# A layer of convolution and gated experts: own convolution output stored with four quads innermost, transposes into temporaries, images turned into place by the scaling

## The chip, the cores and the metric

The kernel runs on the 8 cores of one Trainium2 chip. Each core owns 32 of 256 images for the layer's output. The time is the device time in microseconds (us) of the slowest core. Engine names in the profile: PE is TensorE (PEld its weight loads), DVE is VectorE, ACT is ScalarE, POOL is GpSimd, SP is SyncE.

## What is computed

```python
def conv(x, P, lam, gamma, beta):          # x: (256, 128, 32, 32)
    y = einsum('bchw,ckh->bckw', x, P)     # per channel, over the rows h
    y = lam[0] * y
    y = where(y >= 0, y, 0.2 * y)
    mean = mean(y, axis=(0, 2, 3)); var = mean(y**2, axis=(0, 2, 3)) - mean**2
    return gamma * (y - mean) * rsqrt(var + 1e-5) + beta

x = x + conv(layernorm_over_channels(x), P, lam, gamma, beta)
t = tokens(x)                              # (256, 1024, 128)
t = t + ffn(layernorm(t), gate_w, gate_b, weight1, weight2)
return from_tokens(t)
# ffn: logits = x gate_w + gate_b; softmax over the 1024 tokens for each of 64 experts;
# each expert pools its 8 best tokens, runs one hidden layer of 512 (gelu),
# and its output goes back to these tokens, weighted.
```

All data is float32. The mean and the variance of the batch norm go over all 256 images, so every core convolves all of them and takes statistics; it keeps the convolution's output of its own 32 alone.

## The kernel before

**First stage (to about 755 us).** The images come in 16 chunks of 16 (`GB`), in `arena_g` (two chunks, `chunk_at`) and for a part in `arena_w` (`xin`). A unit is four images; there are 64. VectorE takes the statistics over channels (L864), ScalarE and VectorE and GpSimd work out the reciprocal root, and the three engines share the unit's 32 normalisations (L719 ScalarE 13, L882 VectorE 2, L1054 GpSimd 17). TensorE convolves a chunk in 8 steps (`convolve(m)`, `m` from 0 to 127, L497); a step covers four quads of four channels each, and fills one half of PSUM (four banks, `w` from 0 to 3). A step may begin when the step two before it has been evicted.

ScalarE evicts with the leaky ReLU (`evict(m)`). Of even steps it evicts all four quads for VectorE; of odd steps three, and the fourth by itself with a sum (L695 or L692), then its squares (`square(m)`, L709 or L706). VectorE takes `bn_stats` of each quad (`finish(m)`, L893). On ScalarE the order is written out by hand: for each unit `evict` and `square` of an odd step, half of the normalisations, `evict` and `square` of an even step, the next root, the other half.

For steps 0 to 111 an eviction goes to a buffer `ev` in `arena_w`. The last two chunks (`own(g)`, steps 112 to 127) are the core's own images. Their evictions write into the chunk itself in place of the normalised input, four instructions for the four `w` (L682). Within an image of 1024 elements the place of an output is `q*32 + a*8 + k`: quad `q` of 32, `a` (the `w` of the eviction) of 4, `k` of 8. A partition holds `j*32 + ` row, with `j` the channel within the quad. The instruction thus writes runs of eight elements.

**Second stage (about 755 to 975 us).** It runs over the 32 own images in 16 pairs, in a software pipeline (`run_phase2`, `step2`), with each engine's order written by hand. For an image `n = 2*q + b`:

- `turn_y` (VectorE, L932): a stream transpose, which transposes within 32 by 32 blocks, moves the channels' quads onto the partitions. It reads `y_of(n)` (place `n` of `arena_g`) and writes `slot(n)`, which is place `n - 1`, or `spare` for image 0. So the images move down by one place. Both sides step by 32 elements (128 bytes) from one element to the next.
- `scaled_y` (ScalarE, L752): the batch norm's scale and bias in place, 1024 dense elements.
- `add` (GpSimd, L1104): a DMA that adds the image's `own_x` onto the slot.
- `turn_x1` (TensorE, L540), `copy_x1` (ScalarE, L759) and `stats` (VectorE, L942); then `rstd` (GpSimd, L1094 and L1097), which sets `r_ready`.
- Then the gate: `logits` (L547), their scaling (VectorE, L958, waits for `r_ready` of both images), transposes (L561), the 8 greatest (L970), `exp` (ScalarE, L774), `match_replace` (L952), a subtraction (GpSimd, L1110), the pooling matmuls (L573) and small copies (L778 writes two columns of each of the 64 experts in `pooled`).

VectorE's order within a step is: L952, L958, `turn_y(p+2, 0)`, `stats(p+1, 0)`, `turn_y(p+2, 1)`, L970 with two small ones, `stats(p+1, 1)`, L981, L984. ScalarE's is: `copy_x1(p+1, 0)`, `scaled_y(p+2, 0)`, `copy_x1(p+1, 1)`, `scaled_y(p+2, 1)`, `exp`, small ones. GpSimd's is: L1110, `add(p+2, 0)`, `rstd(p+1, 0)`, `add(p+2, 1)`, `rstd(p+1, 1)`. The first pair's transposes stand ahead of the batch norm's final sums.

**After that** come the experts' layers (loads of the weights), and the weighted outputs are added onto the slots and stored.

Of the kernel before, what the change touches and what calls it, by code (L numbers as in the profile page):

```python
# [14 lines left out]
HW = 1024  # L15
S = 32
WQ = 4
# [41 lines left out]
def own(g):  # L59
    return g >= CHUNKS - OWN_CHUNKS  # L60


def dve_quads(m):

    return QG - m % 2
# [22 lines left out]
def wait_for(eng, semaphore, count):  # L88

    if count > 0:  # L90
        eng.wait_ge(semaphore, count)


def metaformer_program(nc, own_x, own_tiles, rest_tiles, conv_p, lam, gamma, beta, gate_w, gate_b,
# [4 lines left out]
    with ExitStack() as ctx:  # L99
# [113 lines left out]

        def slot(n):

            return spare if n == 0 else arena_g[:, (n - 1) * HW:n * HW]

        def y_of(n):
            return arena_g[:, n * HW:(n + 1) * HW]


        def unit(a):
            return arena_w[:, a:a + EG * HID]
# [99 lines left out]
        out_here = sem("out_here")  # L323
        block = ctx.enter_context(nc.Block())

        def quad_y(g, w, q, count):

            return chunk_at[g % 2].rearrange("p b (q a k) -> p a q b k", k=KW, a=WQ)[:, w, q:q + count, :, :]

        def quad_all(g, q):  # L330

            return chunk_at[g % 2].rearrange("p b (q a k) -> p q a b k", k=KW, a=WQ)[:, q, :, :, :]

        def quad_dense(g, q):

            return chunk_at[g % 2].rearrange("p b (q a k) -> p q b a k", k=KW, a=WQ)[:, q, :, :, :]

        def evicted(m):

            return ev[m % 2].rearrange("p (w f) -> p w f", w=WQ)  # L340
# [323 lines left out]
        def _(act):  # L664
# [82 lines left out]
            def step2(p, first, early, mid, late, later, last_):  # L747
                def scaled_y(q, b):

                    wait_for(act, ty_ready, 2 * q + b + 1)  # L750
                    here = slot(2 * q + b)
                    act.activation(here, here, ACT.Identity, bias=bn_b, scale=bn_a).then_inc(t_ready, 1)  # L752

                def copy_x1(q, b):
                    wait_for(act, tx_ready, 2 * q + b + 1)

                    wait_for(act, pool_ready, q - 3)
                    wait_for(act, tx_stats, 2 * (q - 3))
                    act.activation(x1t[q % 4, b].rearrange("p k c -> p (k c)"), psx[b], ACT.Copy).then_inc(tx_copied, 1)  # L759

                if early:
                    copy_x1(p + 1, 0)
                if first:
                    scaled_y(p + 2, 0)
                if early:
                    copy_x1(p + 1, 1)
                if first:
                    scaled_y(p + 2, 1)
                if mid:

                    wait_for(act, nb_ready, p + 1)
                    wait_for(act, m_ready, p)
                    wait_for(act, inv_ready, p)
                    act.activation(ex, pslt, ACT.Exp, bias=small[:, 1:2], accum_out=small[:, 2:3]).then_inc(e_done, 1)  # L774
                    act.activation(ex8, mx8, ACT.Exp, bias=small[:, 1:2]).then_inc(e8_done, 1)
                if last_:
                    wait_for(act, pt_ready, p - 2)
                    act.activation(pooled[:, :, 2 * (p - 3):2 * (p - 3) + 2].rearrange("p e b -> p b e"),  # L778
                                   banks(1, 1)[:, 0:P].rearrange("p (b e) -> p b e", b=2), ACT.Copy).then_inc(pt_taken, 1)
                if later:  # L780

                    wait_for(act, pool_ready, p - 1)
                    wait_for(act, inv_ready, p - 1)
                    wait_for(act, pt_ready, p - 2)
                    act.activation(pl_raw, psy[:, 0:P], ACT.Identity, scale=inv[:, p - 2:p - 1],
                                   accum_out=pl_sum[:, 0:1]).then_inc(pl_step, 1)
                    wait_for(act, pl_step, 2 * p - 3)
                    act.activation(pl_sum[:, 1:2], pl_sum[:, 0:1], ACT.Identity, scale=-1.0 / P).then_inc(pl_step, 1)
                    wait_for(act, pl_step, 2 * p - 2)
                    act.activation(pl, pl_raw, ACT.Identity, bias=pl_sum[:, 1:2]).then_inc(pl_done, 1)  # L790
# [42 lines left out]
        def _(dve):  # L833
# [52 lines left out]
            def finish(m):  # L886
                g, t = divmod(m, GROUPS)
                wait_for(dve, v_done, m + 1)
                wait_for(dve, f_acc, 3 * (g - 1))
                wait_for(dve, f_sq, 2 * (g - 1))  # L890
                for b in range(dve_quads(m)):
                    src = quad_dense(g, t * QG + b) if own(g) else evicted(m)[:, :, b * COLS:(b + 1) * COLS]
                    dve.bn_stats(y_st[g % 2][:, t, b, :, :].rearrange("p h t -> p (h t)"), src).then_inc(y_dve, 1)  # L893

            stats(0, 0)
            stats(0, 1)
# [31 lines left out]
            def turn_y(q, b):  # L928

                n = 2 * q + b  # L930
                wait_for(dve, ty_ready, n)
                dve.transpose(slot(n).rearrange("p (s a k) -> p a k s", a=WQ, k=KW),  # L932
                              y_of(n).rearrange("p (q a k) -> p a k q", k=KW, a=WQ)).then_inc(ty_ready, 1)

            def step2(p, first, early, mid, late, later, last_):
                def stats(q, b):
# [228 lines left out]
```

## Time and profile before

| | before |
|---|---|
| median of 3 runs | 1165.41 us (1163.93 to 1168.93) |
| span of the profiled execution, slowest core (6) | 1159.7 us |
| spans of the eight cores | 1147.4 to 1159.7 us |
| busy: TensorE matmuls | 640.2 us |
| busy: VectorE | 907.6 us |
| busy: ScalarE | 762.3 us |
| busy: GpSimd | 740.5 us |
| stream transposes (L932), 31 of 32 | 65.0 us, 2098 ns each |
| scalings (L752), 31 of 32 | 38.5 us, 1241 ns each |
| evictions of own chunks (L682), 64 | 29.4 us |
| `bn_stats` of own chunks (L893), 56 | 34.5 us, 675 ns each |

The span goes from the first to the last instruction of the core; the time of a run has some 6 us more around it. Busy shares are means over stages in which different engines are full, so a stretch has to be read by itself.

### The profile page before, as it was taken

To read this page: it belongs to the slowest core of one execution; us is meant where nothing else is said; L and a number is where in the kernel's file an instruction comes from. 1 tells how busy PE (TensorE), PEld (TensorE's weight loads), DVE (VectorE), ACT (ScalarE), POOL (GpSimd) and SP (SyncE) were. 2 spreads that over 40 slices of the span, in tenths; PEclk is the share of its full clock that TensorE was granted. 3 is DMA by queue.
4 is the path that set the end of the run, shared out by engine and by line. 5 is a ranking of instruction groups with operands and counts; after the bars stand their busy time and mean duration, and the time that the engine had idled before them with its cause. 6 is when DMAs were issued, how large, how long until landed. Compare 5 with 4: busy or idle time off the path is not lost.

```text
span 1159.7 us, 48958 instructions; the slowest of 8 cores (1147.4 to 1159.7 us)
## 1 busy us (share of the span) xinstructions
PE 640.2 (55%) x19593; PEld 485.2 (42%) x19593; DVE 907.6 (78%) x2084; ACT 762.3 (66%) x1560; POOL 740.5 (64%) x1745
## 2 busy tenths in 40 slices
PE   0055555556545645554544556646778676766373
PEld 0044444444433434433433344445677674433221
DVE  4789999999999989888889797649999983111084
ACT  2489999999999989878879799625556552100010
POOL 3699988998898888778788788036666662000000
PEclk9999998555555555555555555658889999888698
DMA  8955484375376376274353640045766656999999
GB/s 226 318 193 212 149 288 177 136 282 202 118 270 218 115 256 215 82 259 180 149 221 127 240 150 5 4 73 113 137 135 128 129 129 222 322 317 322 290 330 340
DMA packets 70126, 225.50 MB, mean 194 GB/s; under 512 B 4300, under 2 KB 8268, under 8 KB 69772
## 3 DMA queue, kind: packets, MB, share of 16 engines
q1 hardware_dynamic: 58156, 187.77, 46.5%
q0 software_dynamic: 4608, 16.78, 8.9%
q10 hardware_dynamic: 7136, 17.83, 4.3%
q8 instruction: 155, 2.54, 0.9%
q14 instruction: 71, 0.58, 0.2%
HBM read 196.15 MB, written 26.08 MB: 192 GB/s over the span
## 4 chain that ended last, share of the span: by engine, by line
POOL 31%; issue 21%; PE 15%; DVE 11%; DMA 11%; ACT 7%; ACTq 1%; SPq 1%; DVEq 0%; POOLq 0%
POOL arena_g L1054 23%; PE ps L497 9%; DMA arena_w<-weight 6%; ACT arena_g L719 3%; DVE arena_g L932 3%; DMA arena_g<-rest_tiles 3%; PE ps L658 2%; DVE arena_w L942 1%; DVE arena_s L864 1%; DVE arena_g L1020 1%; DVE arena_w L970 1%; ACT arena_w L685 1%; POOL arena_w L1097 1%; ACTq L805 1%; DVE arena_w L952 1%
## 5 line engine op out<-in xcount | busy, mean ns | idle before, releaser
L497 PE MATMUL ps<-arena_g,arena_w 32*32 32x128 f32 x16384 | 376.9, 409 | 320.5 <-issue 260.1
L497 PEld LDWEIGHTS ps<-arena_g,arena_w 32*32 32x32 f32 x16384 | 289.6, 135 | 407.5 <-issue 379.9
L1054 POOL TENSOR_SCALAR arena_g<-arena_g,arena_s 128x128 f32<-128x128 f32 x538 | 239.7, 466 | 4.1 <-POOL arena_s L1046 4.1
L1054 POOL TENSOR_SCALAR arena_g<-arena_w,arena_s 128x128 f32<-128x128 f32 x538 | 237.2, 461 | 7.5 <-POOL arena_s L1046 7.5
L893 DVE BATCH_NORM_STATS2 arena_s<-arena_w 128x6 f32<-128x512 f32 x392 | 240.0, 671 | 0.2 <-issue 0.2
L685 ACT ACTIVATE arena_w<-ps 128x2048 f32<-128x2048 f32 x112 | 185.0, 1652 | 60.8 <-PE ps L497 58.0
L864 DVE BATCH_NORM_STATS2 arena_s<-arena_w 128x6 f32<-128x256 f32 x512 | 169.8, 408 | 11.6 <-DMA arena_w<-rest_tiles 11.6
L864 DVE BATCH_NORM_STATS2 arena_s<-arena_g 128x6 f32<-128x256 f32 x512 | 169.6, 407 | 8.8 <-DMA arena_g<-rest_tiles 8.8
L719 ACT ACTIVATE arena_g<-arena_w,arena_s 128x128 f32<-128x128 f32 x418 | 167.8, 486 | 10.5 <-POOL arena_s L1046 10.4
L719 ACT ACTIVATE arena_g<-arena_g,arena_s 128x128 f32<-128x128 f32 x418 | 167.9, 485 | 7.4 <-POOL arena_s L1046 7.4
L813 ACT ACTIVATE arena_s<-ps 128x512 f32<-128x512 f32 x16 | 9.6, 598 | 87.1 <-PE ps L614 87.1
L1016 DVE COPY arena_w<-ps 128x128 f32<-128x128 f32 x16 | 4.7, 291 | 78.5 <-PE ps L634 76.4
L932 DVE STREAM_TRANSPOSE arena_g<-arena_g 128x1024 f32<-128x1024 f32 x31 | 65.0, 2098 | 0.1
L759 ACT ACTIVATE arena_w<-ps 128x1024 f32<-128x1024 f32 x32 | 32.7, 1022 | 45.4 <-PE ps L540 45.1
L1104 POOL DMA_DIRECT2D arena_g<-own_x x31 | 28.7, 926 | 52.4 <-ACT arena_g L752 40.5
L872 DVE RECIPROCAL arena_s<-arena_s 128x32 f32<-128x32 f32 x64 | 22.3, 349 | 49.2 <-ACT arena_s L668 48.3
L752 ACT ACTIVATE arena_g<-arena_g,bn 128x1024 f32<-128x1024 f32 x31 | 38.5, 1241 | 33.4 <-DVE arena_g L932 33.4
L540 PE MATMUL ps<-ident,arena_g 128*128 128x128 f32 x248 | 41.9, 325 | 30.7 <-DMA arena_g<-own_x 20.4
L1097 POOL TENSOR_TENSOR arena_w<-arena_w,neg_half 128x8 f32<-128x8 f32 x32 | 53.3, 1667 | 4.7
L942 DVE BATCH_NORM_STATS2 arena_w<-arena_w 128x6 f32<-128x256 f32 x128 | 45.4, 421 | 11.1 <-ACT arena_w L759 10.8
L658 PE MATMUL ps<-arena_w 64*128 64x512 f32 x128 | 33.9, 652 | 28.1 <-ACT arena_w L827 22.4
L540 PEld LDWEIGHTS ps<-ident,arena_g 128*128 128x128 f32 x248 | 35.6, 171 | 33.0 <-issue 32.7
(130 smaller groups left out, 1012.2 us busy)
## 6 DMA issues: line engine op xcount, KB each, us to landing
arena_g<-rest_tiles SPq DMA_DIRECT2D x28, 2048.0 KB, 14.8
arena_w<-rest_tiles SPq DMA_DIRECT2D x27, 2048.0 KB, 9.3
arena_w<-weight SPq DMA_DIRECT2D x32, 1024.0 KB, 13.1
arena_g<-own_x POOLq DMA_DIRECT2D x31, 512.0 KB, 5.6
out<-arena_g ACTq DMA_DIRECT2D x31, 512.0 KB, 11.3
arena_w<-own_tiles SPq DMA_DIRECT2D x4, 2048.0 KB, 8.7
arena_g<-own_tiles SPq DMA_DIRECT2D x4, 2048.0 KB, 12.1
m_scratch<-arena_w SPq DMA_DIRECT2D x16, 512.0 KB, 2.6
```

Source lines behind the costliest of these rows:

```text
L497: last = pe.matmul(half[S * j:S * j + S, w * 512 + b * COLS:w * 512 + (b + 1) * COLS], pw[rows, j * QUADS + q, :], z[g % 2][rows, :, :, (4 ...
L540: last = pe.transpose(psx[b][:, k, :], slot(2 * q + b)[:, k * P:k * P + P], ident[:, :])
L658: last = pe.matmul(sum_of(2 * p + b)[:, h * 512:h * 512 + 512], oe[p % 2][b * E:b * E + E, :], m4[p % M_RING][b * E:b * E + E, h * 512:h * ...
L685: act.activation(evicted(m)[:, :, 0:cut_at], half[:, :, 0:cut_at], ACT.Prelu, alpha=NEG_SLOPE).then_inc(v_done, 1)
L719: last = act.activation(home(n)[:, k, :, :], raw(n)[:, k, :, :], ACT.Identity, bias=ln_nmr[i][:, s:s + 1], scale=ln_r[i][:, s:s + 1])
L752: act.activation(here, here, ACT.Identity, bias=bn_b, scale=bn_a).then_inc(t_ready, 1)
L864: last = dve.bn_stats(st[:, s:s + 2, :].rearrange("p k t -> p (k t)"), raw(GI * u + b)[:, k:k + 2, :, :].rearrange("p k q j -> p q j k"))
L893: dve.bn_stats(y_st[g % 2][:, t, b, :, :].rearrange("p h t -> p (h t)"), src).then_inc(y_dve, 1)
L932: dve.transpose(slot(n).rearrange("p (s a k) -> p a k s", a=WQ, k=KW), y_of(n).rearrange("p (q a k) -> p a k q", k=KW, a=WQ)).then_inc(ty_ ...
L942: last = dve.bn_stats(st[:, k:k + 2, :].rearrange("p k t -> p (k t)"), place[:, k:k + 2, :].rearrange("p k c -> p c k"))
L1054: last = pool.tensor_scalar(home(n)[:, k, :, :], raw(n)[:, k, :, :], ln_r[i][:, s:s + 1], ln_nmr[i][:, s:s + 1], ALU.mult, ALU.add)
L1097: pool.tensor_tensor(r2[q % 3].rearrange("p (k b) -> p b k", b=2)[:, b, :], var2[:, b, :], neg_half[:, 0:8], ALU.pow).then_inc(r_ready, 1)
```

## The change

Three things change.

- **Layout of the own convolution's output.** An image of 1024 elements is now ordered `t*128 + a*32 + k*4 + i`: step `t` of 8, `a` of 4, `k` of 8, and the four quads `i` of a step innermost. `own_quads` and `own_dense` are views of it, and `quad_y` and `quad_all` are built on them. The evictions L682 and L692 so write single elements at a step of four (16 bytes), and the squares L706 read so. VectorE's `bn_stats` of own chunks take two quads in one instruction over half of the images each, so that the even and the odd elements of the stream are one quad each; a third quad is taken by itself. Their number and size stay.
- **Transposes.** `turn_y` reads runs of four elements at a step of 128 and writes dense rows into one of two temporaries, `turned[b]` (`spare`, and 1024 elements at `rows_at` in `arena_w`). It waits for the scaling of the image two before (`t_ready`), which reads the temporary, in place of the transpose before.
- **Scaling.** `scaled_y` reads the temporary in dense order and writes `slot(n)`, element by element at a step of 32 (128 bytes). `slot(n)` is now place `n` of `arena_g`, and `y_of` is gone.

```diff
--- before.py
+++ after.py
@@ -213,11 +213,9 @@
 
         def slot(n):
 
-            return spare if n == 0 else arena_g[:, (n - 1) * HW:n * HW]
-
-        def y_of(n):
             return arena_g[:, n * HW:(n + 1) * HW]
 
+        turned = [spare, arena_w[:, rows_at:rows_at + HW]]
 
         def unit(a):
             return arena_w[:, a:a + EG * HID]
@@ -323,17 +321,21 @@
         out_here = sem("out_here")
         block = ctx.enter_context(nc.Block())
 
+        def own_quads(g, t):
+
+            return chunk_at[g % 2].rearrange("p b (t a k i) -> p t a i b k", t=GROUPS, a=WQ, k=KW)[:, t, :, :, :, :]
+
+        def own_dense(g, t):
+
+            return chunk_at[g % 2].rearrange("p b (t f i) -> p t b f i", t=GROUPS, i=QG)[:, t, :, :, :]
+
         def quad_y(g, w, q, count):
 
-            return chunk_at[g % 2].rearrange("p b (q a k) -> p a q b k", k=KW, a=WQ)[:, w, q:q + count, :, :]
+            return own_quads(g, q // QG)[:, w, 0:count, :, :]
 
         def quad_all(g, q):
 
-            return chunk_at[g % 2].rearrange("p b (q a k) -> p q a b k", k=KW, a=WQ)[:, q, :, :, :]
-
-        def quad_dense(g, q):
-
-            return chunk_at[g % 2].rearrange("p b (q a k) -> p q b a k", k=KW, a=WQ)[:, q, :, :, :]
+            return own_quads(g, q // QG)[:, :, q % QG, :, :]
 
         def evicted(m):
 
@@ -748,8 +750,9 @@
                 def scaled_y(q, b):
 
                     wait_for(act, ty_ready, 2 * q + b + 1)
-                    here = slot(2 * q + b)
-                    act.activation(here, here, ACT.Identity, bias=bn_b, scale=bn_a).then_inc(t_ready, 1)
+                    act.activation(slot(2 * q + b).rearrange("p (s w) -> p w s", s=S),
+                                   turned[b].rearrange("p (w s) -> p w s", s=S),
+                                   ACT.Identity, bias=bn_b, scale=bn_a).then_inc(t_ready, 1)
 
                 def copy_x1(q, b):
                     wait_for(act, tx_ready, 2 * q + b + 1)
@@ -888,9 +891,20 @@
                 wait_for(dve, v_done, m + 1)
                 wait_for(dve, f_acc, 3 * (g - 1))
                 wait_for(dve, f_sq, 2 * (g - 1))
-                for b in range(dve_quads(m)):
-                    src = quad_dense(g, t * QG + b) if own(g) else evicted(m)[:, :, b * COLS:(b + 1) * COLS]
-                    dve.bn_stats(y_st[g % 2][:, t, b, :, :].rearrange("p h t -> p (h t)"), src).then_inc(y_dve, 1)
+                count = dve_quads(m)
+                if own(g):
+                    for b in range(0, count - 1, 2):
+                        for h in range(2):
+                            here = slice(h * GB // 2, (h + 1) * GB // 2)
+                            dve.bn_stats(y_st[g % 2][:, t, b:b + 2, h, :],
+                                         own_dense(g, t)[:, here, :, b:b + 2]).then_inc(y_dve, 1)
+                    if count % 2:
+                        dve.bn_stats(y_st[g % 2][:, t, count - 1, :, :].rearrange("p h t -> p (h t)"),
+                                     own_dense(g, t)[:, :, :, count - 1]).then_inc(y_dve, 1)
+                else:
+                    for b in range(count):
+                        dve.bn_stats(y_st[g % 2][:, t, b, :, :].rearrange("p h t -> p (h t)"),
+                                     evicted(m)[:, :, b * COLS:(b + 1) * COLS]).then_inc(y_dve, 1)
 
             stats(0, 0)
             stats(0, 1)
@@ -928,9 +942,9 @@
             def turn_y(q, b):
 
                 n = 2 * q + b
-                wait_for(dve, ty_ready, n)
-                dve.transpose(slot(n).rearrange("p (s a k) -> p a k s", a=WQ, k=KW),
-                              y_of(n).rearrange("p (q a k) -> p a k q", k=KW, a=WQ)).then_inc(ty_ready, 1)
+                wait_for(dve, t_ready, n - 1)
+                dve.transpose(turned[b].rearrange("p (f s) -> p f s", s=S),
+                              slot(n).rearrange("p (t f i) -> p f t i", t=GROUPS, i=QG)).then_inc(ty_ready, 1)
 
             def step2(p, first, early, mid, late, later, last_):
                 def stats(q, b):
```

## Rows read from the trace of the kernel before

**Rows 1.** Stretches: us; PE, PEld, DVE, ACT, POOL busy us (instructions); PEclk; DMA share; GB/s.
```profile
685.00:722.00 37.00, 19.87 (x858) 14.93 (x840) 31.84 (x76) 36.29 (x94) 33.98 (x90) 0.50 0.22 87
722.00:755.00 33.00, 20.77 (x1024) 16.67 (x1024) 20.95 (x32) 22.16 (x55) 2.92 (x12) 0.60 0.02 4
800.00:950.00 150.00, 112.98 (x1581) 101.81 (x1576) 146.99 (x253) 86.41 (x148) 100.52 (x89) 0.89 0.66 134
```
**Rows 2.** Timeline of VectorE, second stage: start us, duration us, instruction, idle before.
```profile
853.76 2.09 DVE L932 STREAM_TRANSPOSE arena_g<-arena_g 128x1024 f32<-128x1024 f32 x1
...
857.07 2.10 DVE L932 STREAM_TRANSPOSE arena_g<-arena_g 128x1024 f32<-128x1024 f32 x1
...
864.62 1.23 DVE L958 TENSOR_TENSOR arena_w<-ps,arena_w 128x1024 f32<-128x1024 f32 x1
865.77 2.07 DVE L932 STREAM_TRANSPOSE arena_g<-arena_g 128x1024 f32<-128x1024 f32 x1
```
**Rows 3.** Timeline of ScalarE, the same period.
```profile
855.95 1.24 ACT L752 ACTIVATE arena_g<-arena_g,bn 128x1024 f32<-128x1024 f32 x1 [1.43 <-DVE arena_g L932]
857.10 1.00 ACT L759 ACTIVATE arena_w<-ps 128x1024 f32<-128x1024 f32 x1
859.26 1.24 ACT L752 ACTIVATE arena_g<-arena_g,bn 128x1024 f32<-128x1024 f32 x1 [1.16 <-DVE arena_g L932]
```
**Rows 4.** Timeline of GpSimd, the same period.
```profile
857.73 0.93 POOL L1104 DMA_DIRECT2D arena_g<-own_x  x1 [2.55 <-ACT arena_g L752]
...
859.06 1.67 POOL L1097 TENSOR_TENSOR arena_w<-arena_w,neg_half 128x8 f32<-128x8 f32 x1
861.05 0.93 POOL L1104 DMA_DIRECT2D arena_g<-own_x  x1 [0.32 <-issue]
...
862.78 1.67 POOL L1097 TENSOR_TENSOR arena_w<-arena_w,neg_half 128x8 f32<-128x8 f32 x1
```
**Rows 5.** Timeline of ScalarE, end of the first stage.
```profile
721.27 1.60 ACT L682 ACTIVATE arena_g<-ps 128x384 f32<-128x384 f32 x4
...
725.36 2.06 ACT L682 ACTIVATE arena_g<-ps 128x512 f32<-128x512 f32 x4 [1.09 <-PE ps L497]
728.24 1.64 ACT L682 ACTIVATE arena_g<-ps 128x384 f32<-128x384 f32 x4 [0.82 <-PE ps L497]
729.74 0.63 ACT L692 ACTIVATE arena_g<-ps 128x512 f32<-128x512 f32 x1
...
731.25 2.06 ACT L682 ACTIVATE arena_g<-ps 128x512 f32<-128x512 f32 x4
...
752.23 0.19 ACT L706 ACTIVATION_READ_ACCUMULATOR arena_w<-arena_g 128x1 f32 x1
```
**Rows 6.** Timeline of GpSimd, its last normalisations.
```profile
714.45 7.50 POOL L1054 TENSOR_SCALAR arena_g<-arena_g,arena_s 128x128 f32<-128x128 f32 x17 [0.24 <-POOL arena_s L1046]
```
**Rows 7.** Groups by form: line, operation, shapes, count, busy us, mean ns, idle before.
```profile
L719 ACT ACTIVATE arena_g<-arena_g,arena_s 128x128 f32<-128x128 f32 x418 | 167.9, 485 | 7.4 <-POOL arena_s L1046 7.4
...
L759 ACT ACTIVATE arena_w<-ps 128x1024 f32<-128x1024 f32 x32 | 32.7, 1022 | 45.4 <-PE ps L540 45.1 <-DVE arena_w L942 0.3
...
L682 ACT ACTIVATE arena_g<-ps 128x512 f32<-128x512 f32 x32 | 16.4, 595 | 2.7 <-PE ps L497 2.6
...
L682 ACT ACTIVATE arena_g<-ps 128x384 f32<-128x384 f32 x32 | 13.0, 496 | 5.2 <-PE ps L497 3.6 <-DVE arena_s L893 1.7
...
L778 ACT ACTIVATE pooled<-ps 128x128 f32<-128x128 f32 x16 | 6.1, 382 | 8.1 <-PE ps L580 8.1
...
L741 ACT ACTIVATE gwt<-ps 128x64 f32<-128x64 f32 x1 | 0.2, 197 | 0.0
```
**Rows 8.** Each source line's own durations, ns: min/median/max.
```profile
L864 DVE BATCH_NORM_STATS2 arena_s<-arena_g x512: 368/408/428, 37.1 to 706.7; 128x6 f32<-128x256 f32 x171
...
L942 DVE BATCH_NORM_STATS2 arena_w<-arena_w x128: 376/417/470, 772.0 to 956.8; 128x6 f32<-128x256 f32 x128
```
**Rows 9.** Page, DMA issues: engine, count, KB each, median us to landing.
```profile
arena_g<-own_x POOLq DMA_DIRECT2D x31, 512.0 KB, 5.6
```

## The prediction

> **What bounds the kernel now.** I read the table of stretches first, then one period of the second stage on each engine, then the end of the first stage. The change touches two places: the last 16 of the 128 convolution steps (the core's own two chunks, from 685 to 755 us), and the 32 stream transposes with their scalings (753 to 943 us).
>
> In the second stage VectorE is the bound: busy 147.0 of 150 us, with ScalarE at 86 and GpSimd at 101 [rows 1]. One period is 12.01 us, from the transpose at 853.76 to the same one at 865.77, and a pair's two transposes take 2.1 us each of it, where a dense pass over as many elements (L958) takes 1.23 [rows 2]. On ScalarE the first scaling starts 2.19 us after the first transpose, the copy of x1 stands between the scalings, and the second scaling waits for the second transpose [rows 3]. GpSimd issues an accumulating DMA behind each scaling and works out a reciprocal root behind each DMA issue; the last root ends at 864.45, just as VectorE comes to L958 at 864.62 [rows 4, 2].
>
> At the end of the first stage it is another engine. From 685 to 722 ScalarE is busy 36.29 of 37 us, VectorE 31.8 [rows 1]: whatever ScalarE gets there is paid. GpSimd's last normalisations end at 721.95, ScalarE is through with its own when it begins the eviction at 721.27, so ScalarE's slack against GpSimd is 0.6 us [rows 5, 6]. From 725.36 to 752.42 stand the last eight evictions with their squares, four pairs in 27.06 us, with idle time on ScalarE before most of them (1.09 and 0.82 us before the first two) [rows 5].
>
> **The change, part by part.** *Transposes.* Both sides of the transpose now step 128 bytes from element to element; afterwards it reads runs of four elements and writes dense rows. The trace has no dense stream transpose. The bounds are a dense pass, 1.23 us, and no change, 2.1 us [rows 2]. I take 1.23, since the 2.05 ns per element of now has no other visible reason than the steps: VectorE saves 0.87 us each, 1.74 a pair.
>
> *Scalings.* ScalarE reads rows and writes single elements 128 bytes apart. One instruction before already writes so: L778, which puts 128 elements of PSUM into `pooled` at a step of 32 elements, takes 382 ns. Dense copies out of PSUM take 197 ns for 64 elements (L741) and 1022 for 1024 (L759), so 0.86 ns per element, and 252 ns for 128; L778 pays 130 ns more, 1.0 ns per element [rows 7]. A scaling of 1024 then goes from 1.24 to 2.26 us. Below: L719 reads and writes pairs of elements 64 bytes apart at 485 ns for 128, and the scaling's own 1240 ns less 896 elements at 0.86 is 470, so a pair per step costs next to nothing [rows 7, 3]. The scaling doesn't write pairs, so L778 is the nearest row.
>
> *Evictions of own chunks.* They wrote runs of eight elements; now each element stands 16 bytes from the one before. Their bounds are the same two rows: nothing (L719), or 1.0 ns per element (L778). No row has a step of 16 bytes with single elements. I take L778 again, because it writes one element at a time and L719 two. Four instructions of 512 get 0.51 us each (595 ns now), four of 384 get 0.38 (496 ns now), and the last quad of odd steps 0.51 [rows 7]: 2.05 us for an even step, 2.05 for an odd one. The square of the last quad (eight times) reads at 16 bytes: 0 to 0.51 us each, taken as 0, by VectorE's reads at a step of 512 bytes (L942, 417 ns against 408 for L864) [rows 8].
>
> Here a rule speaks against the change. L942 alternates between two far places with each element and pays 9 ns in 408 [rows 8]; L778's writes pay 130 ns in 252 [rows 7]. The Trainium skill (SBUF — State Buffer, section Door 1: The DMA port swizzle, its note on cachelines) says that SBUF has 16-byte cachelines, that accesses need at least two hits on a line for full bandwidth, and that each crossing is penalised. By it both new write patterns of ScalarE, one float32 per line, would pay, as L778 does; the sum would be the 1185.2 of below; by L942, if ScalarE were like it, it would be the 1142.8 of the first rival. The rule is only half borne out here.
>
> *Statistics on VectorE.* As many instructions of 512 elements as before, reading pairs or singles of a run of four: taken as 0 by L942; if the 28 of the last eight steps paid 0.5 us each, VectorE's 20.95 us from 722 to 755 [rows 1] would be 35, still within ScalarE's new 37 (next part), hence hidden. *Waits.* A transpose now waits for the scaling of two images earlier instead of the transpose before; that scaling (855.95, 1.24 long) ended 8.6 us before the next period's transpose (865.77), so nothing [rows 2, 3]. Behind the waiting transpose VectorE's statistics and maxima would queue, and TensorE for them. No image is shifted by a place any more; nothing depends on that.
>
> **Where it falls.** First stage, up to the last normalisation: four even and three odd own evictions stand on ScalarE ahead of it, 7 x 2.05 = 14.4 us, less the slack of 0.6: +13.8 [rows 5, 6]. Then the eviction at 721.27 with its square, which took 1.50 + 1.51 us and ended at 724.28, ends 2.05 later, at 726.3 where the next eviction started at 725.36: +1.0. Then four pairs, each back to back on ScalarE: even 2.06 + 2.05, odd 1.50 + 1.54 (729.74 less 728.24 by four instructions), last quad with its square 1.51 + 0.51 (729.74 to 731.25): 9.17 us, four times 36.7 against 27.06: +9.6. Together **+24.4**. TensorE's matmuls lie under it.
>
> Filling the second stage: one scaling ahead of the first transfer, +1.0. The first pair of transposes lies under the batch norm's sums, so nothing is gained there.
>
> Second stage: VectorE's sum falls to 12.01 - 1.74 = 10.27 us. What is late next is a chain over three engines. From the start of the first transpose: 1.32 (2.19 less 0.87) to the scaling; 1.15 + 1.02 to the copy; 1.0 to the second scaling; 2.26 to its end: 6.75. Then 0.55 to the DMA issue (859.26 + 1.24 to 861.05), 3.0 to the end of the root (857.73 to 860.73, the undisturbed one), 1.32 to the next transpose (864.45 to 865.77): **11.6 us** [rows 2 to 4]. The first root ends at 3.6 + 0.5 + 3.0 = 7.1, within 7.3, and doesn't add. The first transfer is issued at 3.6 + 0.5 = 4.1, takes 5.6 us to land [rows 9], and TensorE turns its image at the period's end: covered, with 1.9 us to spare. Fourteen periods have transposes: 14 x 0.4 = **-5.6**.
>
> Sum: +24.4 + 1.0 - 5.6 = **+19.8 us**. The profiled execution has a span of 1159.7 us and the median is 1165.4; the 5.7 us around the span stay. So 1165.4 + 19.8 = **1185.2**.
>
> **Rivals.**
> *Single writes cost ScalarE nothing* (the side of faster). L719's pairs speak for it, L778 against. Then the first stage is unchanged, and the period is the larger of VectorE's 10.27 and the GpSimd chain 1.32 + 1.24 + 0.55 + 3.0 + 3.0 + 1.32 = 10.4: 14 x 1.6 = -22.6, **1142.8**. With x ns per element the total is about 42x - 23, so it is faster below some 0.55 ns.
> *Only the 128-byte step costs*, the 16-byte step doesn't, as for a conflict between places rather than lines: +1.0 - 5.6, **1160.8**.
> *The transposes stay at 2.1 us*, since they are as slow by nature with four-byte elements: the chain is 11.6 + 0.87 = 12.5, 14 x 0.48 = +6.7 in place of -5.6: **1197.5**. No dense transpose in the trace speaks against it. The Trainium skill (Vector Engine (DVE) Microarchitecture Reference, section 3.8 The reshape front-end and per-opcode configuration) has the transpose sustain one element per cycle and lane; no row here shows that.
> *Half the price on the 16-byte step*: +12 + 1 - 5.6, 1173.
>
> **How the numbers follow.** Forecast 0.58 (its term of 1.0 ns may be 0.8 to 1.1, and the squares may add 3.5: 1178 to 1190), slow transposes 0.10, half the price 0.07, only 128 bytes 0.13, nothing 0.12. A measurement of this kernel can tell about 0.5% (5.8 us) from no change. Faster: 0.12, and 0.04 of the 128-byte case; same: 0.09 of that case and 0.05 of others near zero; slower: the rest, 0.70. The range leaves out the case of nothing and the far end of slow transposes: 1157 to 1199.
>
> **What would show it.** L682 at 512 elements near 1.1 us where it took 0.6, ScalarE without idle time from 685 to the end of the evictions, the last eviction ending some 24 us later; L932 near 1.2 us; L752 (its new place) near 2.26; a period of 11.6 us with the chain of waits going over ScalarE and GpSimd and VectorE idle for over 1 us. It would be wrong if L682 stays at 0.6, if L932 stays at 2.1, or if ScalarE's longer evictions fall into idle time that I take for busy.

## The result, and the profile after

| | before | changed |
|---|---|---|
| median | 1166.73 us | 1183.88 us |
| ratio, 95% interval | | 1.0161, 1.014 to 1.0183 |
| span of the profiled execution | 1159.7 us | 1182.0 us |
| VectorE busy | 907.6 us | 886.8 us |
| ScalarE busy | 762.3 us | 812.9 us |

The change made the kernel slower by 1.6%, some 19 us. The kernel before was timed again beside each group of runs: it took 1166.7 us beside the change, 1167.9 beside the first four experiments below, and 1162.9 beside the last three. So kernels of different groups are compared by their ratios to it, and not by their times.

The groups by form of the changed kernel come first (busy us, mean ns; the lines have moved: L753 is the scaling, L946 the transpose, L684 the own eviction, L694 the last quad, L708 its square, L902 the statistics of a single quad):

```profile
L753 ACT ACTIVATE arena_g<-arena_w,bn 128x1024 f32<-128x1024 f32 x32 | 70.0, 2192 | 13.0 <-DVE bn L1017 8.3 <-DVE arena_w L946 4.7
...
L946 DVE STREAM_TRANSPOSE arena_w<-arena_g 128x1024 f32<-128x1024 f32 x32 | 39.3, 1232 | 2.5 <-ACT arena_g L753 2.4 <-DVE arena_s L902 0.2
...
L684 ACT ACTIVATE arena_g<-ps 128x512 f32<-128x512 f32 x32 | 29.2, 1083 | 0.0
...
L684 ACT ACTIVATE arena_g<-ps 128x384 f32<-128x384 f32 x32 | 23.1, 910 | 0.0
...
L694 ACT ACTIVATE arena_g<-ps 128x512 f32<-128x512 f32 x8 | 9.1, 1140 | 0.0
L708 ACT ACTIVATE arena_w<-arena_g 128x512 f32<-128x512 f32 x8 | 9.0, 1130 | 0.8
...
L902 DVE BATCH_NORM_STATS2 arena_s<-arena_g 128x6 f32<-128x512 f32 x8 | 8.5, 1069 | 0.0
```

The transpose takes 1232 ns where it took 2098, the scaling 2192 where it took 1241 [rows 2, 3]. The own eviction takes 1083 ns for 512 elements and 910 for 384, against 595 and 496 [rows 7]. The single statistic takes 1069 against 675. The square takes 1130 against 630, by its line in the kernel before:

```profile
L706 ACT ACTIVATE arena_w<-arena_g 128x512 f32<-128x512 f32 x8 | 5.0, 630 | 0.7
```

The stretches of the end of the first stage, and 150 us of the second (us; PE, PEld, DVE, ACT, POOL busy; clock; DMA share; GB/s):

```profile
685.00:728.00 43.00, 18.85 (x825) 14.10 (x815) 30.92 (x72) 42.72 (x83) 33.17 (x88) 0.50 0.18 72
728.00:773.00 45.00, 22.48 (x1024) 17.18 (x1024) 25.62 (x37) 42.12 (x65) 3.08 (x12) 0.50 0.01 3
820.00:970.00 150.00, 111.83 (x1573) 100.50 (x1573) 129.81 (x254) 103.36 (x147) 102.31 (x91) 0.91 0.67 138
```

ScalarE is full in both parts of the first stage's end: 42.72 of 43 us and 42.12 of 45, its last eviction and square ending at 770.59, where it had idle time in the second part before [rows 1]. In the second stage VectorE went from 147 busy us of 150 to 130, and nothing else is full: ScalarE 103, GpSimd 102.

The last evictions on ScalarE's timeline (start, duration), which answer to rows 5:

```profile
731.80 2.81 ACT L684 ACTIVATE arena_g<-ps 128x384 f32<-128x384 f32 x4
...
736.70 6.39 ACT L684 ACTIVATE arena_g<-ps 128x512 f32<-128x512 f32 x8
742.79 1.16 ACT L694 ACTIVATE arena_g<-ps 128x512 f32<-128x512 f32 x1
...
745.17 6.42 ACT L684 ACTIVATE arena_g<-ps 128x512 f32<-128x512 f32 x8
```

A pair of steps takes 8.47 us (736.70 to 745.17), eight evictions 6.09 of it, back to back. The own eviction ahead of the last eight starts at 731.80, where it started at 721.27.

One period of the second stage on ScalarE and on GpSimd, which answer to rows 3 and 4 (the transpose of this period starts at 871.67, the next at 883.01, the one after at 894.98):

```profile
873.00 2.22 ACT L753 ACTIVATE arena_g<-arena_w,bn 128x1024 f32<-128x1024 f32 x1 [0.96 <-DVE arena_w L946]
875.02 1.05 ACT L762 ACTIVATE arena_w<-ps 128x1024 f32<-128x1024 f32 x1
875.98 2.18 ACT L753 ACTIVATE arena_g<-arena_w,bn 128x1024 f32<-128x1024 f32 x1
...
884.06 1.03 ACT L762 ACTIVATE arena_w<-ps 128x1024 f32<-128x1024 f32 x1 [3.46 <-PE ps L542]
884.98 2.20 ACT L753 ACTIVATE arena_g<-arena_w,bn 128x1024 f32<-128x1024 f32 x1
```

```profile
875.76 0.93 POOL L1118 DMA_DIRECT2D arena_g<-own_x  x1 [3.07 <-ACT arena_g L753]
...
877.09 1.67 POOL L1111 TENSOR_TENSOR arena_w<-arena_w,neg_half 128x8 f32<-128x8 f32 x1
878.72 0.92 POOL L1118 DMA_DIRECT2D arena_g<-own_x  x1
...
880.03 1.67 POOL L1111 TENSOR_TENSOR arena_w<-arena_w,neg_half 128x8 f32<-128x8 f32 x1
```

From 871.67 the predicted chain is to be seen piece by piece: scaling at 873.00, copy at 875.02, second scaling at 875.98, second DMA issue at 878.72, root from 880.03 to 881.70, next transpose at 883.01. That is 11.34 us. GpSimd's first root, behind the first scaling and its DMA issue, ends at 878.76, just as the second issue starts: two chains end here together, and by these rows a shorter second scaling alone would bring this period little. The next period takes 11.97, and the chain of waits shows why (start, us, what):

```profile
873.00 2.23 ACT arena_g L753
875.76 6.89 DMA arena_g<-own_x
882.79 1.08 PE ps L542 x8
...
884.98 2.21 ACT arena_g L753
```

The scaling at 873.00 is followed by its transfer, and TensorE gets the image 6.89 us after the transfer's issue. TensorE's transposes, a copy, and the next scaling at 884.98 follow: a loop of 11.98 us over the transfer.

A table of stages makes the sum. Each number is a mean over all eight cores, worked out from the first and last starts of the lines: (a) from the start of the last eviction that isn't of own chunks to the first stream transpose, (b) from there to the first scaling of logits (L958 before), (c) from the first to the last of these (15 periods), (d) from there to the end of the kernel.

| us | a | b | c | d | ratio to before |
|---|---|---|---|---|---|
| before | 73.2 | 27.1 | 178.8 | 200.1 | |
| changed | 90.9 | 27.9 | 176.3 | 204.4 | 1.0161 |
| old layout, rows and scatter | 73.8 | 28.8 | 184.8 | 204.3 | 1.0100 |
| layout alone | 91.0 | 26.9 | 173.5 | 205.4 | 1.0119 |
| pairs | 91.0 | 26.3 | 162.9 | 205.3 | 1.0037 |
| old layout, pairs | 73.3 | 27.0 | 176.7 | 203.9 | 1.0009 |
| pairs everywhere | 73.3 | 26.2 | 163.4 | 203.4 | 0.9858 |
| changed, half transfers | 91.0 | 26.2 | 174.2 | 202.1 | 1.0125 |
| changed, quads first | 75.1 | 28.0 | 175.5 | 202.9 | 1.0011 |

So the change costs 17.7 us in (a) and 0.8 in (b), and gives back 2.5 in (c), +16.0 together. (The second stage gains more in "layout alone", 5.3 us, and most with pairs, 15.9.) Part (d) is loads of weights and stores; it lies between 202 and 205 us in all kernels but the one before, whose trace is of another session, and I can't tell whether its 200 is more than that.

### The profile page after: what moved, and what is told of

It is laid out like the page before. It is cut to its first block, busy times and chain, and to the rows that moved or that the text cites. A ratio compares the mean times of both kernels' runs of the same rounds, so it can differ in the third digit from the quotient of the medians.

```text
span 1182.0 us, 48957 instructions; the slowest of 8 cores (1168.9 to 1182.0 us)
## 1 busy us (share of the span) xinstructions
PE 634.9 (54%) x19593; PEld 481.5 (41%) x19593; DVE 886.8 (75%) x2084; ACT 812.9 (69%) x1560; POOL 739.4 (63%) x1745
## 4 chain that ended last, share of the span: by engine, by line
issue 24%; POOL 19%; PE 19%; ACT 15%; DMA 14%; DVE 5%; ACTq 1%; SPq 1%; DVEq 0%; POOLq 0%
PE ps L499 13%; POOL arena_g L1068 12%; DMA arena_w<-weight 7%; ACT arena_g L721 5%; DMA arena_g<-own_x 4%; ACT arena_g L753 3%; ACT arena_g L684 3%; DMA arena_g<-rest_tiles 3%; POOL arena_w L1111 2%; PE ps L660 2%; ACT arena_w L687 1%; PE ps L542 1%; DVE arena_s L867 1%; DVE arena_g L1034 1%; ACTq L808 1%
## 5 line engine op out<-in xcount | busy, mean ns | idle before, releaser
L1068 POOL TENSOR_SCALAR arena_g<-arena_g,arena_s 128x128 f32<-128x128 f32 x538 | 237.0, 467 | 4.1 <-POOL arena_s L1060 4.1
L753 ACT ACTIVATE arena_g<-arena_w,bn 128x1024 f32<-128x1024 f32 x32 | 70.0, 2192 | 13.0 <-DVE bn L1017 8.3
L1034 DVE TENSOR_TENSOR arena_g<-ps,arena_g 128x1024 f32<-128x1024 f32 x32 | 37.4, 1218 | 25.2 <-PE ps L660 25.2
L1050 POOL TENSOR_SCALAR arena_s<-arena_s 128x32 f32<-128x32 f32 x64 | 16.6, 260 | 60.4 <-DVE arena_s L875 56.4
```

The source lines that it names most:

```text
L753: act.activation(slot(2 * q + b).rearrange("p (s w) -> p w s", s=S), turned[b].rearrange("p (w s) -> p w s", s=S), ACT.Identity, bias=bn_b ...
L1034: dve.tensor_tensor(slot(n), banks(2 * (n % 4), 2), slot(n), ALU.add).then_inc(added, 1)
L1068: last = pool.tensor_scalar(home(n)[:, k, :, :], raw(n)[:, k, :, :], ln_r[i][:, s:s + 1], ln_nmr[i][:, s:s + 1], ALU.mult, ALU.add)
```

## The experiments

**Old layout, rows and scatter.** Evictions and statistics stay as before; only `turn_y`, `scaled_y` and the places of the images change, the last two as in the changed kernel. The transpose's edit:

```diff
-                dve.transpose(slot(n).rearrange("p (s a k) -> p a k s", a=WQ, k=KW),
-                              y_of(n).rearrange("p (q a k) -> p a k q", k=KW, a=WQ)).then_inc(ty_ready, 1)
+                dve.transpose(turned[b].rearrange("p (f s) -> p f s", s=S),
+                              slot(n).rearrange("p (q f) -> p f q", q=QUADS)).then_inc(ty_ready, 1)
```

> The own chunks keep the layout, evictions and statistics of before; the transposes read at a step of 128 bytes as before, but write dense rows into the two temporaries, and the scaling scatters as in the changed kernel. Theory (single writes 16 bytes apart on ScalarE are the whole cost of the first stage, and of a transpose only the write side costs): the evictions end as early as before, L682 at 595 ns; the transpose takes 1.23 us; the period of the second stage is 11.9 us as in the changed kernel; 1164 to 1168 us, no change against before. Rival A (the transpose needs dense reads as well): it stays between 1.6 and 2.1 us, the period grows to 12.3, 1171 to 1174 us. Rival B (the first stage's 18 us come from something else than the layout): 1183.

Ratio 1.0100 (1.0054 to 1.0146), 1178.2 us. Its groups:

```profile
L931 DVE STREAM_TRANSPOSE arena_w<-arena_g 128x1024 f32<-128x1024 f32 x32 | 63.0, 1973 | 2.5 <-ACT arena_g L749 2.4 <-DVE arena_s L892 0.2
...
L680 ACT ACTIVATE arena_g<-ps 128x512 f32<-128x512 f32 x32 | 16.4, 592 | 4.3 <-PE ps L495 3.6 <-DVE arena_s L892 0.8
```

Part (a) is back at 73.8, so the layout of the own output is all of the first stage's cost. But the theory that only the write side of a transpose costs has fallen: dense rows written and single elements read at 128 bytes give 1973 ns, where both sides dense give 1232. Part (c) is 6.0 us longer than before, 12.3 us a period, as rival A had it. The time is 4 us above rival A's range, and the rest of the miss stands in (b) and (d), which are 1.7 and 4.2 us longer than before.

**Layout alone.** The new layout with the old manner of transposing and scaling: the transpose writes into the slot one place lower, and the scaling is dense and in place. The transpose's edit:

```diff
-                dve.transpose(turned[b].rearrange("p (f s) -> p f s", s=S),
-                              slot(n).rearrange("p (t f i) -> p f t i", t=GROUPS, i=QG)).then_inc(ty_ready, 1)
+                dve.transpose(slot(n).rearrange("p (s f) -> p f s", s=S),
+                              y_of(n).rearrange("p (t f i) -> p f t i", t=GROUPS, i=QG)).then_inc(ty_ready, 1)
```

> The new layout, evictions and statistics alone; the transposes read runs of four, write at a step of 128 bytes into the slot one place lower, and the scaling is dense and in place, as before. Theory (write side of the transpose costs): transposes at 2.1 us, scaling 1.24, period 12.0 as before, evictions as in the changed kernel: before plus 18, 1183 to 1186 us. Rival A (the read side costs): transposes at 1.2 us without any scattered scaling, period 10.4, 1162 to 1165 us.

Ratio 1.0119 (1.0085 to 1.0154), 1181.4 us, with 91.0 us in part (a). The transpose, now with dense reads and single writes:

```profile
L947 DVE STREAM_TRANSPOSE arena_g<-arena_g 128x1024 f32<-128x1024 f32 x31 | 61.1, 1972 | 0.1
```

Either side alone, at a step of 128 bytes, holds the transpose near 1.97 us; both together cost 2.10. The change needed both of its halves to make it 1.23: the layout for the reads, the temporary for the writes.

But the second half didn't pay for itself. Part (c) is 173.5 us here (172.4 to 174.4 on the eight cores) and 176.3 in the changed kernel (174.8 to 177.4), against 178.8 before. VectorE is still full here (busy 97.98 us from 820 to 920), and 28 transposes shorter by 0.13 us make 3.5 of the 5.3 us; the rest is open. Transposes of 1.23 us, bought with scattered scalings, bring less.

**Pairs.** The temporary holds two blocks' elements side by side. The transpose writes at a step of 8 bytes, the scaling writes pairs.

```diff
-                dve.transpose(turned[b].rearrange("p (f s) -> p f s", s=S),
-                              slot(n).rearrange("p (t f i) -> p f t i", t=GROUPS, i=QG)).then_inc(ty_ready, 1)
+                dve.transpose(turned[b].rearrange("p (w s j) -> p w j s", s=S, j=2),
+                              slot(n).rearrange("p (t w j i) -> p w j t i", t=GROUPS, j=2, i=QG)).then_inc(ty_ready, 1)
...
-                    act.activation(slot(2 * q + b).rearrange("p (s w) -> p w s", s=S),
-                                   turned[b].rearrange("p (w s) -> p w s", s=S),
+                    act.activation(slot(2 * q + b).rearrange("p (s w j) -> p w s j", s=S, j=2),
+                                   turned[b].rearrange("p (w s j) -> p w s j", s=S, j=2),
```

> The changed kernel, but the temporary keeps two neighbouring blocks' elements side by side: the transpose writes single elements at a step of 8 bytes, and the scaling writes pairs of elements at a step of 128 bytes. Theory (a price is paid where an instruction touches each 16-byte line once; two touches are free, as L719 has it): transpose 1.23 us, scaling 1.24, VectorE is the bound again at 10.3 to 10.4 us a period; 1183.9 less 14 x 1.5, so 1161 to 1165 us. Rival (any step other than one element costs): transpose at 2.1, scaling at 1.7 or more, slower than the changed kernel.

Ratio 1.0037 (1.001 to 1.0063), 1171.0 us. The two groups:

```profile
L753 ACT ACTIVATE arena_g<-arena_w,bn 128x1024 f32<-128x1024 f32 x32 | 41.3, 1294 | 15.1 <-DVE bn L1017 8.2 <-DVE arena_w L946 6.9
...
L946 DVE STREAM_TRANSPOSE arena_w<-arena_g 128x1024 f32<-128x1024 f32 x32 | 39.8, 1246 | 1.7 <-ACT arena_g L753 1.5 <-DVE arena_s L902 0.2
```

Two touches of a line cost little, on either engine: the transpose stays at 1.25 us, the scaling falls from 2.19 to 1.29, where dense it took 1.24. Part (c) is 162.9 us, 13.4 less than in the changed kernel. The expected 14 times 1.5 us was too much. The transposes at 862.04, 872.47 and 883.13 are 10.4 and 10.7 us apart, as expected, but other periods of this kernel have a transfer of up to 7.34 us in the chain of waits, and the mean of the 15 is 10.9.

**Old layout, pairs.** Layout, evictions and statistics of the kernel before, with transposes and scalings in pairs, so the transpose reads single elements at 128 bytes. The new transpose (the scaling is that of "pairs"):

```diff
+                dve.transpose(turned[b].rearrange("p (w s j) -> p w j s", s=S, j=2),
+                              slot(n).rearrange("p (q w j) -> p w j q", q=QUADS, j=2)).then_inc(ty_ready, 1)
```

> The two before together: layout, evictions and statistics of before, transposes and scalings in pairs. Theory: nothing of the first stage's cost and a period of 10.3 to 10.4 us: 1166.7 less 14 x 1.6, so 1143 to 1147 us, below both kernels. Rival A (reads of the transpose cost where they step 128 bytes): transposes above 1.6 us, 1155 or more. Rival B (any step costs): above 1170.

Ratio 1.0009 (0.9981 to 1.0037), 1168.2 us: no change, and rival A's case. The transpose is as slow as in the first experiment, and so the second stage is VectorE's again (busy 97.98 us from 820 to 920):

```profile
L931 DVE STREAM_TRANSPOSE arena_w<-arena_g 128x1024 f32<-128x1024 f32 x32 | 63.4, 1985 | 1.7 <-ACT arena_g L749 1.5 <-DVE arena_s L892 0.2
```

**Quads first.** The changed kernel, its own evictions in another order of the same elements.

```diff
-                        here = half[:, w, 0:cut_at].rearrange("p (q b k) -> p q b k", q=count, k=KW)
-                        last = act.activation(quad_y(g, w, t * QG, count), here, ACT.Prelu, alpha=NEG_SLOPE)
+                        here = half[:, w, 0:cut_at].rearrange("p (q b k) -> p b k q", q=count, k=KW)
+                        last = act.activation(quad_y(g, w, t * QG, count).rearrange("p q b k -> p b k q"), here,
+                                              ACT.Prelu, alpha=NEG_SLOPE)
```

> The changed kernel, but L684 runs through the same elements with the quad innermost: it writes runs of four (three) elements, dense in a line, and reads PSUM at a step of 512 bytes. The last quad and its square keep their single elements. Theory (the writes to SBUF cost, reads of PSUM don't): L684 back at 0.6 and 0.5 us, and with it some 2.7 us of a pair of steps in the first stage: 1183.9 less 10 to 12, 1171 to 1175 us. Rival (the read of PSUM costs at such a step, or the price hangs on the order and not on the line): L684 at 1.0 us or more, 1183 or more.

Ratio 1.0011 (0.9996 to 1.0026), 1163.2 us where the kernel before took 1162.9: the loss is gone by the order of the loops in one instruction. I had expected two thirds of that.

```profile
L684 ACT ACTIVATE arena_g<-ps 128x512 f32<-128x512 f32 x32 | 16.2, 582 | 0.0
...
L684 ACT ACTIVATE arena_g<-ps 128x384 f32<-128x384 f32 x32 | 13.0, 494 | 5.6 <-DVE arena_s L900 5.6
...
L695 ACT ACTIVATE arena_g<-ps 128x512 f32<-128x512 f32 x8 | 8.7, 1082 | 0.0
```

The eviction is back at 582 and 494 ns with PSUM read at a step of 512 bytes. The last quad alone still takes 1082 ns. Part (a) is 75.1 us, 1.9 above before. ScalarE has idle time again: 5.6 us ahead of the evictions of three quads, all of it put down to VectorE's statistics, as 1.7 of 5.2 us were before [rows 7]. What the last quad and its square keep of their price falls partly into such time.

**Pairs everywhere.** Pairs in the temporary, and a layout `u*64 + f*2 + i` with two quads innermost, evicted one quad at a time over all four `w`, two elements to a 16-byte line (the views for the statistics follow the layout and aren't shown).

```diff
+            return chunk_at[g % 2].rearrange("p b (u a k i) -> p u i a b k", u=QUADS // 2, a=WQ, k=KW)[:, q // 2, q % 2, :, :, :]
...
-                    for w in range(WQ):
-                        here = half[:, w, 0:cut_at].rearrange("p (q b k) -> p q b k", q=count, k=KW)
-                        last = act.activation(quad_y(g, w, t * QG, count), here, ACT.Prelu, alpha=NEG_SLOPE)
+                    for b in range(count):
+                        here = half[:, :, b * COLS:(b + 1) * COLS].rearrange("p w (b k) -> p w b k", k=KW)
+                        last = act.activation(quad_all(g, t * QG + b), here, ACT.Prelu, alpha=NEG_SLOPE)
...
+                dve.transpose(turned[b].rearrange("p (w s j) -> p w j s", s=S, j=2),
+                              slot(n).rearrange("p (u w j i) -> p w j u i", u=QUADS // 2, j=2, i=2)).then_inc(ty_ready, 1)
```

> The kernel of pairs (transpose to temporary and scaling in pairs) with another layout of the own chunks, u*64 + f*2 + i: two quads innermost, 16 pairs of quads u outermost. An own eviction now takes one quad over all four w, 512 elements, and steps 8 bytes, two elements to a 16-byte line; statistics and transposes read pairs. Theory (a line touched once costs, touched twice doesn't): evictions and squares back at 0.6 us for 512, the last eviction as early as before, transposes at 1.24, scaling at 1.3, a period of 10.7: the kernel of pairs less its 18 us in the first stage, 1151 to 1156 us, below both kernels. Rival (any step beyond dense costs on ScalarE's eviction): evictions at 1.1 us, 1170.

Ratio 0.9858 (0.9835 to 0.988), 1145.5 us where the kernel before took 1162.9. It beats both kernels.

```profile
L938 DVE STREAM_TRANSPOSE arena_w<-arena_g 128x1024 f32<-128x1024 f32 x32 | 39.6, 1239 | 1.7 <-ACT arena_g L745 1.5 <-DVE arena_s L894 0.2
...
L676 ACT ACTIVATE arena_g<-ps 128x512 f32<-128x512 f32 x56 | 29.3, 607 | 8.2 <-PE ps L491 5.8 <-DVE arena_s L891 1.6 <-DVE arena_s L894 0.7
...
L894 DVE BATCH_NORM_STATS2 arena_s<-arena_g 128x6 f32<-128x512 f32 x8 | 5.4, 675 | 0.0
L700 ACT ACTIVATE arena_w<-arena_g 128x512 f32<-128x512 f32 x8 | 5.3, 660 | 0.7
```

Eviction, square, single statistic and transpose, which left a line with each element on one side or both, are within 30 ns of their prices on runs or dense rows: 607, 660, 675 and 1239 ns. Part (a) is before's 73.3, part (c) is 163.4.

**Half transfers.** The changed kernel, its `own_x` transfers cut to the first half of each image. The kernel leaves the other half of `own_x` out of the sum, so its output is not the layer's; it serves for the time alone.

```diff
-                    pool.dma_start(slot(n), own_x[n, :, :], accum_op=ALU.add).then_inc(x1_sum[n % 4], 16)
+                    pool.dma_start(slot(n)[:, 0:HW // 2], own_x[n, :, 0:HW // 2], accum_op=ALU.add).then_inc(x1_sum[n % 4], 16)
```

> The changed kernel with the accumulating transfers cut to half of each image; the other half of own_x is left out of the sum. Theory (in most periods of the second stage the loop over the transfer ends last: scaling 2.2, issue 0.5, landing about 6 to 7, transpose and copy 2.1; in the rest the chain over both scalings, 11.35): with a shorter landing all periods fall to the chain's 11.3 to 11.4, so 11.9 less 0.5, 14 times: 1183.9 less 7, 1175 to 1179 us. Rival (transfers are covered as predicted): no change, 1183 to 1185.

Ratio 1.0125 (1.0101 to 1.0148), 1175.9 us, 0.36% below the changed kernel's ratio, about 4 us. The median from issue to landing fell from 5.9 to 4.2 us. The intervals of the two ratios overlap, so the time alone doesn't settle it; but part (b) fell by 1.7 us and part (c) by 2.1, and (c) lies between 172.9 and 175.3 us on the eight cores here, between 174.8 and 177.4 in the changed kernel. So the transfers do cost, but less than the 7 us expected. What is left is to be seen in single periods. Two of this kernel, by stretch (columns as above; the granted clock is third from the end):

```profile
847.70:859.80 12.10, 9.66 (x129) 8.77 (x129) 10.40 (x21) 9.07 (x13) 8.01 (x8) 0.86 0.42 88
859.80:871.10 11.30, 8.04 (x129) 7.22 (x129) 10.14 (x20) 7.99 (x13) 7.95 (x8) 1.00 0.43 93
```

The period at clock 1.00 (2.4 GHz throughout) takes 11.3 us; the one at 0.86, a part of which ran at 1.2 GHz, takes 12.1. TensorE's eight transposes of the gate took 1.94 us in the latter and 1.06 in the former:

```profile
849.18 1.94 PE L563 MATMUL ps<-ident,arena_w 128*128 128x128 f32 x8 [1.98 <-DVE arena_w L972]
...
861.26 1.06 PE L563 MATMUL ps<-ident,arena_w 128*128 128x128 f32 x8 [2.42 <-DVE arena_w L972]
```

Behind those of 1.94 us the copy of x1 came 0.6 us late between the two scalings. TensorE had stood idle ahead of both, for longer ahead of those of 1.06 (2.42 us against 1.98), so that idle time doesn't tell the two periods apart. In the changed kernel itself:

```profile
858.60:870.50 11.90, 10.44 (x137) 9.24 (x135) 10.34 (x20) 8.60 (x12) 8.03 (x8) 0.86 0.67 134
870.50:881.90 11.40, 7.20 (x122) 6.35 (x121) 10.18 (x21) 8.44 (x12) 8.04 (x8) 1.00 0.68 142
881.90:893.80 11.90, 8.05 (x129) 7.22 (x129) 10.26 (x20) 8.33 (x12) 7.91 (x8) 1.00 0.63 131
```

At clock 0.86 the period is 11.9, at 1.00 it is 11.4; the third, at 1.00 and 11.9, is the one whose loop over the transfer is shown above. Three loops are near each other, and which ends last changes from period to period. That the clock is a cause is read from these periods, not tested by a run of its own.

## Why the prediction was right, and where its terms were off

It said 1185.2 us for 1165.4 before, +19.8; measured was a ratio of 1.0161, +18.8. The sign, the place and the mechanism of the loss were as forecast. That the sum came within 1 us is luck: its terms were off by more, in both directions.

*What bounds the kernel.* Right on both places: ScalarE at the end of the first stage, VectorE in the second.

*Transposes, 2.1 to 1.23.* Right (1.232). The choice of the lower bound was right, and so was its reason, the steps: either side alone keeps the transpose at 1.97. But that reads cost as well as writes speaks against the argument from L942, by which the prediction took strided reads elsewhere as free.

*Scalings, 1.24 to 2.26.* Right in size (2.19): 0.93 ns per element against 1.0 from L778.

*Evictions, 1.0 ns per element.* The rule from L778 held at 16 bytes: 488 ns for 512 elements is 0.95 ns each. The term that failed is its use: +24.4 us for the first stage, where 17.7 were measured over all cores (18.4 on the profiled one). A duration is not what an instruction takes of a full engine. Eight evictions back to back took 6.09 us, where before four take 2.0 and four 1.5 [rows 5]; 2.6 us more for 3584 elements is 0.72 ns. Neighbours overlap more when each is slower: the eight durations add up to 7.97 us for 6.09 between starts, before to 4.36 for 3.5. A pair of steps was put at 9.17 us and took 8.47.

*Squares and single statistics, taken as free by L942.* Wrong: 500 ns more for a square of 512, 390 ns for a single statistic. From the square's start to the next eviction's is 1.12 us (744.05 to 745.17) where it was 0.71 (730.54 to 731.25), so the eight squares added 3.3 us, which hid a part of the miss of the evictions; the statistics lay under ScalarE, as said. L942 alternates between two places and comes back to each line with the element after the next; it was no row for an access that leaves a line for good. That this is why it is free is my reading, and no run varies it. A step is to be priced by how often it comes back to a line.

*Second stage, 11.6 us a period, -5.6.* The chain over both scalings was right to 0.3 us: 11.34 where nothing else interferes, though GpSimd's first root, counted to end 0.2 us ahead of the second issue, ended together with it. The step that failed is "covered, with 1.9 us to spare". The transfer was counted to land 5.6 us after its issue and only TensorE's transposes were thought to wait for it. But the copy of x1 stands ahead of the next scaling on ScalarE, so the transfer closes a loop of its own, and where the chain of waits shows it, six times, it took between 6.0 and 7.3 us. The 5.6 us were a median; the longest in the kernel before took 7.5. With TensorE's lower clock in other periods, the mean period was 11.90 (800.26 to 955.00 in 13) where it was 12.04 (781.54 to 938.07 in 13), and (c) fell by 2.5 us in place of 5.6.

*Filling, +1.0.* Measured 0.8.

*Rivals.* Free single writes fell with L684 and L753. A price at 128 bytes alone fell: 16 bytes cost the same. Half the price fell for a lone instruction, though 0.72 of 1.0 is what a chain of them paid. Transposes slow by nature fell with 1.23.

The first stage was put 6.7 us too dear, and the second stage's gain 3.1 us too high, so these errors took each other back in part; some 2 to 4 us more lie in part (d), whose cause is open.

The rule of the Trainium skill (SBUF — State Buffer, section Door 1: The DMA port swizzle, its note on cachelines) that accesses want two hits on a 16-byte line agrees with these numbers: single elements at 16 and at 128 bytes pay about the same (0.95 and 0.93 ns), pairs and steps of 8 bytes don't (1294 ns against 1241, 607 against 595). L942's reads leave a line with each element, alternating between two, and pay 9 ns in 408 [rows 8]; there the measurement differs from the rule, and it decides.

## What to carry to other kernels

Price a new access pattern by how many of its elements fall into one 16-byte line of SBUF before it leaves that line for good, and by a row with the same count; where that count is one, try another order of the loops or pairs before moving the work to another engine, since two per line cost at most 53 ns an instruction here, on ScalarE and VectorE, for reads and writes. When the engine is full, price by the distance between starts of neighbours and not by the duration. And before calling a transfer covered, follow it round the loop to the next instruction that its reader's engine has queued behind the copy.

## What the runs showed of the hardware that was not expected

- A stream transpose of 128x1024 float32 takes 1.23 us with both sides dense or at two touches per line, 1.97 with one side at single elements 128 bytes apart, whichever side, and 2.10 with both. The second bad side costs 0.13 us more.
- ScalarE reads PSUM at a step of 512 bytes at no price: 582 ns for 512 elements, against 595 for dense reads. In this eviction the writes to SBUF alone decide.
- In SBUF a step of 8 bytes was as good as free (607 ns for an eviction of 512 elements) and one of 16 bytes was not (1083), as a line of 16 bytes that wants two touches would have it.
- Reads of single elements 16 bytes apart cost on VectorE (1069 ns against 675) and on ScalarE (1130 against 630), while reads that alternate between two places 512 bytes apart don't (417 against 408) [rows 8].
